# A two-block transformer kernel: batch 0's steps and the last tail's orders moved, row statistics of two tiles by ScalarE

**Trace summary.** How to read it: one execution, slowest core, us unless ns; L and a number is a source line. 1 busy time by engine, 2 the same in 40 slices (tenths; PEclk the granted TensorE clock), 3 DMA queues, 4 the chain that set the end, 5 groups by cost and what they waited for, 6 DMA issues and landing times.

```text
span 1259.7 us, 19573 instructions
## 1 busy us (share of the span) xinstructions
PE 1194.1 (95%) x6591; PEld 865.0 (69%) x6591; DVE 727.2 (58%) x1488; ACT 525.0 (42%) x1198; POOL 488.9 (39%) x542
## 2 busy tenths in 40 slices
PE   7999999999999999999999999999899999999980
PEld 4667777667877766877776687777566666666650
DVE  7967655787778678687868866555522222222220
ACT  5964231786322379522247843222323333233320
POOL 1432234461233537033353602221455555555530
PEclk9999999999999999999999999999999999999995
DMA  8012321004233000422300023625799999999747
GB/s 300 4 70 78 137 104 35 2 2 145 88 123 118 22 1 35 146 107 101 107 1 1 35 105 144 224 98 200 258 289 355 349 353 363 345 357 349 187 59 142
DMA packets 45922, 187.04 MB, mean 148 GB/s; under 512 B 6732, under 2 KB 9804, under 8 KB 31380
## 3 DMA queue, kind: packets, MB, share of 16 engines
q1 hardware_dynamic: 30980, 146.18, 30.8%
q0 software_dynamic: 14864, 39.85, 13.9%
HBM read 155.31 MB, written 34.90 MB: 151 GB/s over the span
## 4 chain that ended last, share of the span: by engine, by line
PE 77%; DVE 9%; ACT 7%; issue 3%; POOL 2%; DMA 0%; DVEq 0%; POOLq 0%
PE PS L2704 14%; PE PS L2098 11%; PE PS L2100 11%; PE PS L2099 11%; PE PS L2720 4%; ACT P L910 4%; PE PS L2724 3%; PE PS L2188 3%; PE PS L2207 2%; DVE NM L1483 2%; PE PS L2694 2%; PE PS L2506 1%; PE PS L2507 1%; PE PS L2117 1%; PE PS L2713 1%
## 5 line engine op out<-in xcount | busy, mean ns | idle before, releaser
L2704 PE MATMUL PS<-WE,XGT 128*128 128x384 f32 x512 | 192.7, 499 | 1.5 <-ACT XGT L1195 0.8
L723 POOL CAST HH<-HID 128x512 fp32r<-128x512 f32 x44 | 37.5, 852 | 320.0 <-DVE HID L1887 296.7
L1042 ACT ACTIVATE WHI<-WRAW 128x1280 fp32r<-128x1280 f32 x44 | 56.0, 1272 | 239.6 <-DMA WRAW<-in_ffn 239.6
L2098 PE MATMUL PS<-XTH,WHI 128*128 128x512 f32 x352 | 140.7, 400 | 0.0
L2100 PE MATMUL PS<-XTH,WLO 128*128 128x512 f32 x352 | 138.2, 393 | 0.0
L2099 PE MATMUL PS<-XTL,WHI 128*128 128x512 f32 x352 | 138.0, 392 | 0.0
L910 ACT ACTIVATE P<-PS,NM 128x512 f32<-128x512 f32 (+3 forms) x256 | 131.8, 536 | 13.3 <-DVE NM L1483 13.1
L2704 PEld LDWEIGHTS PS<-WE,XGT 128*128 128x128 f32 x512 | 87.1, 190 | 56.7 <-issue 22.5
L2079 DVE COPY HMT<-PS 128x256 f32<-128x256 f32 x64 | 27.2, 425 | 163.7 <-PE PS L2713 163.7
L1483 DVE TENSOR_REDUCE NM<-PS 128x2 f32<-128x1024 f32 (+4 forms) x104 | 99.6, 971 | 29.9 <-PE PS L2107 29.2
L2188 PE MATMUL PS<-ident,P 128*128 128x128 f32 x640 | 94.5, 279 | 6.6 <-ACT P L910 3.4
(11 more groups left out here) (342 smaller groups left out, 2742.9 us busy)
## 6 DMA issues: line engine op xcount, KB each, us to landing
WE<-in_we SPq DMA_DIRECT2D x64, 1152.0 KB
WRAW<-in_ffn SPq DMA_DIRECT2D x44, 1060.0 KB, 4.9
acc<-HN SPq DMA_DIRECT2D x17, 256.0 KB, 6.7
out<-X SPq DMA_DIRECT2D x4, 1024.0 KB, 4.9
out<-acc POOLq DMA_DIRECT2D x1, 4096.0 KB, 22.9
hx<-HN SPq DMA_DIRECT2D x3, 1152.0 KB, 4.5
XIN<-in_x SPq DMA_DIRECT2D x3, 1024.0 KB, 5.4
CTX<-in_ctx SPq DMA_DIRECT2D x4, 256.0 KB, 2.8
```

What stands on the lines that cost most here:

```text
L1042: act.activation(WHI[slot][:, 0:WD], WRAW[slot][:, 0:WD], ACT.Copy).then_inc(S["wg_hi"], 1)
L2098: pe.matmul(dst, a[0], b_[0], start=first, stop=False, **kw)
L2704: mm = pe.matmul(bank(2 + s % 2, 0, 2 * F1), XGT[s % 2][:, k, :], WE[s][:, k * 2 * F1:(k + 1) * 2 * F1], start=(k == 0), stop=(k == KC - 1))
```

**Timings so far.**

- time of three runs, median (lowest to highest): 1262.13 us (1261.84 to 1263.73)
- the profiled execution: time, its span: 1261.52 us, 1259.7 us
- mean granted TensorE clock: 0.985 of full
- PE busy: 1194.1 us, 95% of the span
- DVE, ACT, POOL busy: 727.2 us (58%), 525.0 us (42%), 488.9 us (39%)
- chain that ended last, by engine: PE 77%, DVE 9%, ACT 7%, issue 3%, POOL 2%

**Computes.**

```python
x = x + attention(layernorm(x), ctx)       # 16 heads, 4 key heads, causal, rotary, RMS norms
x = x + ffn_lora(layernorm(x))             # dense 512 -> 1376 -> 512 plus ranks of 8 experts, top 2
x = x + softmax(norm(similarity(layernorm(x), ctx)))   # a 512 x 512 map per batch
x = x + experts(layernorm(x))              # 64 experts, top 8 of them for each token, 512 -> 192 -> 512
```

**Change tried.**

- **Start:** 36 and 1 unread matmuls in place of 38 and 6. `low_keys` comes behind `first_query(0, 1)`.
- **Batch 0, attention:** the maxima of unit 0 of group 0 are two instructions of one head each. The weights are rounded in the order `bd`, first half of `wo`, second half of `wo` (after groups 0, 1, 2), and `ac` after the last group. GpSimd's two subtractions for `wo` wait until `sums_inv` of group 2 is set, and that for `ac` comes last; TensorE waits for it ahead of batch 0's FFN, and for `bd` and `wo` ahead of the projection. In the later batches unit 0's one instruction counts as two.
- **After the attention, batch 0:** `turned_rest` of tile 0 comes ahead of the aggregates of tiles 2 and 3.
- **Last tail:** the statistics of tiles 2 and 3 are made by ScalarE in two passes: `row_mean` (Identity scaled by -1/512, accumulated: the negative mean) and `row_variance` (Square with that as bias, accumulated). VectorE drops two `stats_x3` and half of the aggregates, and has one more small operation for the variances and one more for the shifts. `exp_y(3)` comes ahead of `turned(1)`. In `last_list` the matmul of `SLOTS` goes behind `positions`, and the unread matmuls are 0, 9, 2 and 17.
- **Experts:** `gathered_T(1)` stands in the middle of `expert_in(0)`, and ScalarE's copy for expert 1 ahead of `expert_silu(0, 0)`.

The diff, cut to what is spoken of:

```diff
@@ -58,7 +58,7 @@
 AHEAD = 8
-FILL = (38, 6)
+FILL = (36, 1)
 BY_ACT = set("stack_sb_a p_ready ring_a e_ready out_sb oT_last_hi xT4_sb lgt_exp ctxT_sb kv_act kv_row wg_hi wd_hi xn_ready "
@@ -388,7 +390,12 @@
     MU, GP = len(MAX_UNITS), NT * HPG
-    SPLIT_UNIT, MAXIMA = 4, MU + 1
+    SPLIT_UNITS = (0, 4)
+    MAXIMA = MU + len(SPLIT_UNITS)
+
+    def maxima_until(gi, i, part):
+
+        return 1 + MAXIMA * gi + i + sum(u < i for u in SPLIT_UNITS) + 1 + part
@@ -601,7 +608,7 @@
             sp.dma_start(rows(hidden_rows, NT)[:, 0:2, :], HN[:, 0:2, 0:C]).then_inc(S["hx_stored"], 16)
-            sp.wait_ge(pool_parts, 3 + 2)
+            sp.wait_ge(pool_parts, 4 + 2)
             alone(sp, "sp")
@@ -758,11 +765,17 @@
                 split_output(0, g - 2)
-            for i, (low, raw, high) in enumerate(((bdL, bd_raw, bdH), (acL, ac_raw, acH), (woL, wo_raw, woH))):
+
+            def weights_low(i, low, raw, high):
+
                 pool.wait_ge(setup_act, SPLITS + i + 1)
-                whole = (slice(None),) * len(low.shape)
-                pool.tensor_tensor(low[whole], raw[whole], high[whole], ALU.subtract).then_inc(pool_parts, 1)
+                pool.tensor_tensor(low, raw, high, ALU.subtract).then_inc(pool_parts, 1)
+            weights_low(0, bdL[:, :], bd_raw[:, :], bdH[:, :])
+            pool.wait_ge(S["sums_inv"], 1 + G - 1)
+            for i, ks in ((1, slice(0, 2)), (2, slice(2, KC))):
+                weights_low(i, woL[:, ks, :], wo_raw[:, ks, :], woH[:, ks, :])
             split_output(0, G - 2)
+            weights_low(3, acL[:, :, :], ac_raw[:, :, :], acH[:, :, :])
             first_norm(0)
@@ -888,9 +901,9 @@
                     act.wait_ge(setup_loaded, SETUP_LOADED)
-                high, raw = ((bdH, bd_raw), (acH, ac_raw), (woH, wo_raw))[i]
-                whole = (slice(None),) * len(high.shape)
-                act.activation(high[whole], raw[whole], ACT.Copy).then_inc(setup_act, 1)
+                high, raw = ((bdH[:, :], bd_raw[:, :]), (woH[:, 0:2, :], wo_raw[:, 0:2, :]),
+                             (woH[:, 2:KC, :], wo_raw[:, 2:KC, :]), (acH[:, :, :], ac_raw[:, :, :]))[i]
+                act.activation(high, raw, ACT.Copy).then_inc(setup_act, 1)
@@ -902,10 +915,10 @@
                 t, n0, nh, at, width = MAX_UNITS[i]
-                act.wait_ge(S["s_max"], 1 + MAXIMA * gi + (i + 2 if i > SPLIT_UNIT else i + 1))
+                act.wait_ge(S["s_max"], maxima_until(gi, i, 0))
                 for n in range(n0, n0 + nh):
-                    if i == SPLIT_UNIT and n == HPG // 2:
-                        act.wait_ge(S["s_max"], 1 + MAXIMA * gi + i + 2)
+                    if i in SPLIT_UNITS and n == n0 + nh // 2:
+                        act.wait_ge(S["s_max"], maxima_until(gi, i, 1))
                     c0, c = at + (n - n0) * width, t * HPG + n
@@ -1000,6 +1013,8 @@
                 unload(G - 1)
+                if not tail:
+                    weights_high(G - 1)
                 if tail:
@@ -1146,14 +1161,30 @@
                                    ACT.Copy).then_inc(S["xT4_sb"], 1)
+
+                def row_mean(t):
+
+                    act.wait_ge(S["x3_ready"], 1 + NT * b + t + 1)
+                    act.activation(UNREAD[t - 2][:, :], X[:, t, :], ACT.Identity, scale=-1.0 / C,
+                                   accum_out=row_stats[:, t - 2:t - 1]).then_inc(setup_act, 1)
+
+                def row_variance(t):
+
+                    act.wait_ge(setup_act, SPLITS + 4 + 2 * t - 3)
+                    act.activation(UNREAD[4 - 2 * (t - 2) - 2][:, :], X[:, t, :], ACT.Square, bias=row_stats[:, t - 2:t - 1],
+                                   accum_out=row_stats[:, t:t + 1]).then_inc(setup_act, 1)
                 exp_y(0)
...
                 exp_y(2)
+                exp_y(3)
                 turned(1)
-                exp_y(3)
                 turned(2)
+                row_mean(2)
                 turned(3)
+                row_variance(2)
+                row_mean(3)
+                row_variance(3)
@@ -1208,8 +1239,8 @@
             gathered_T(0, 0)
+            gathered_T(1, 1)
             expert_silu(0, 0)
-            gathered_T(1, 1)
@@ -1384,8 +1415,8 @@
             first_query(0, 0)
+            first_query(0, 1)
             low_keys()
-            first_query(0, 1)
             for n in range(HPG):
@@ -1538,9 +1569,12 @@
                     x2(b, 3)
-                maximum(0, 0)
                 if tail:
+                    maximum(0, 0)
                     x2(b, 0)
+                else:
+                    maximum(0, 0, 0)
+                    maximum(0, 0, 1)
                 maximum(0, 1)
@@ -1769,6 +1803,13 @@
+            def turned_rest(b, t):
+
+                dve.wait_ge(S["xT_hi"], 1 + NT * b + t + 1)
+                sl = slice(t * P, (t + 1) * P)
+                sig(dve.tensor_tensor(XTL[:, :, sl], bank(TURNED_BANK[t]).rearrange("p (k q) -> p k q", k=KC),
+                                      XTH[:, :, sl], ALU.subtract), "xT_lo", NT * b + t + 1)
+
             def after_attention(a):
@@ -1789,17 +1830,15 @@
                 x1(3)
-                step.need(stats_x1(3))
+                second = stats_x1(3)
+                if a == 0:
+                    turned_rest(0, 0)
+                step.need(second)
                 aggregate(2, 4)
...
                 last = b == B - 1
-                def turned_rest(t):
-                    dve.wait_ge(S["xT_hi"], 1 + NT * b + t + 1)
-                    sl = slice(t * P, (t + 1) * P)
-                    sig(dve.tensor_tensor(XTL[:, :, sl], bank(TURNED_BANK[t]).rearrange("p (k q) -> p k q", k=KC),
-                                          XTH[:, :, sl], ALU.subtract), "xT_lo", NT * b + t + 1)
@@ -1826,20 +1865,21 @@
                     wg_rest(0, 0)
-                turned_rest(0)
-                if b == 0:
-                    turned_rest(1)
+                if b > 0:
+                    turned_rest(b, 0)
+                else:
+                    turned_rest(b, 1)
                 shifts(b, 2, 2, 4)
                 if b > 0:
-                    turned_rest(1)
+                    turned_rest(b, 1)
                 else:
...
                 wg_begin(1, 1)
-                turned_rest(2)
+                turned_rest(b, 2)
                 wg_part(1, 0, WB1 // 2)
-                turned_rest(3)
+                turned_rest(b, 3)
                 if b > 0:
@@ -2016,20 +2056,24 @@
                 chosen(0, top(0))
-                stats_x3(b, 2)
-                chosen(1, top(1))
-                chosen(2, top(2))
+                second, third = top(1), top(2)
+                chosen(1, second)
+                chosen(2, third)
                 step.need(chosen(3, top(3)))
                 sig(dve.tensor_scalar(MK[:, :, :], SR[:, :, :], 0.5 * ABSENT, None, ALU.is_lt), "mk_ready", b + 1)
-                step.need(stats_x3(b, 3))
-                aggregate()
-                variances(b, 6, EPS_LN)
+                aggregate(0, 2)
+                step(dve.tensor_scalar(sm[0][:, 0:2], MV[:, 0:2, 1], EPS_LN, None, ALU.add))
                 step(dve.tensor_scalar(AT[:, :, :], SR[:, :, :], 0.5 * ABSENT, FAR, ALU.is_ge, ALU.mult))
+                dve.wait_ge(setup_act, SPLITS + 4 + 4)
+                sig(dve.tensor_scalar(sm[0][:, 2:NT], row_stats[:, 2:4], 1.0 / C, EPS_LN, ALU.mult, ALU.add), "norm_in",
+                    NORMS * b + 6)
                 positions(b, 1)
...
                 inverse_root(b, 6)
-                dve.scalar_tensor_tensor(out=sm[4][:, :], in0=MV[:, :, 0], scalar=-1.0, in1=sm[1][:, :], op0=ALU.mult,
-                                         op1=ALU.mult).then_inc(S["shift_ready"], 1)
+                step.post(dve.scalar_tensor_tensor(out=sm[4][:, 0:2], in0=MV[:, 0:2, 0], scalar=-1.0, in1=sm[1][:, 0:2],
+                                                   op0=ALU.mult, op1=ALU.mult))
+                dve.tensor_tensor(sm[4][:, 2:NT], row_stats[:, 0:2], sm[1][:, 2:NT],
+                                  ALU.mult).then_inc(S["shift_ready"], 1)
                 dve.scalar_tensor_tensor(out=nmx[:, :], in0=t8[:, :, 0], scalar=-1.0, in1=sm[1][:, :], op0=ALU.mult,
@@ -2438,15 +2482,14 @@
                 b = B - 1
-                pe.wait_ge(S["pair_out"], 1 + 2 * b)
-                pe.matmul(bank(0), ident[:, :], SLOTS[:, :], start=True, stop=False, skip_group_check=True)
                 pe.wait_ge(S["pos_taken"], 1 + b)
...
                               skip_group_check=True)
-                keep_clock(3, 2)
                 positions(b, 1)
-                keep_clock(3, 16)
+                pe.wait_ge(S["pair_out"], 1 + 2 * b)
+                pe.matmul(bank(0), ident[:, :], SLOTS[:, :], start=True, stop=False, skip_group_check=True)
+                keep_clock(3, 9)
                 for t in range(NT):
@@ -2460,7 +2503,7 @@
                 mm.then_inc(S["list_ps"], 1)
-                keep_clock(3, 22)
+                keep_clock(3, 17)
```

(9 more changed lines are left out.)

**After the run.** The edit hardly moved the run time (-0.14%).

The changed kernel takes **1260.59 us** (median of 20 runs, 1259.68 to 1261.42) against 1261.88 (20 runs, 1261.0 to 1264.81) beside it on the same chip: ratio 0.9986, 95% interval 0.998 to 0.9992. Forecast were 3.5 us off the time; 1.3 came. The span of the profiled execution goes from 1259.7 to 1259.2.

A forecast was written before the change was run, and what follows sets the result against it. TensorE was taken to bound nearly every slice, so gains count only where it waits. Terms 0.6 + 0.85 + 0 + 0.9 + 0.75 + 0.4 = 3.5 us gave a median of 1258.6, range 1256.9 to 1261.2.

The forecast's parts named there:

- Start, 0.6: Start of batch 0: fewer fillers and later `low_keys` bring the first maximum earlier, 0.6 us won, bounds 0 and 1.2.
- End of group 2, 0.85: Batch 0's attention: the spreading copy no longer waits for GpSimd's subtraction, 0.85 us won, bounds 0.5 and 1.8.
- After the attention of batch 0, 0: Behind batch 0's attention: `turned_rest` moves ahead but aggregates come later, 0 us, bounds -0.3 and 0.3.
- Those stretches start earlier as a whole by what is won ahead of them: Batches 0 to 3's FFNs and the experts: nothing changes there, so they pass on all that is won earlier.
- Last tail, 0.9: Last `x3` to `IDX`: VectorE sheds two statistics and half an aggregate, 0.9 us won, bounds 0.3 and 1.4.
- the 0.97 that the sum removes: Last tail behind the mask: 0.69 of statistics, 0.15 of a wait and 0.13 of aggregates go from VectorE.
- The wait for GpSimd's power: Last tail: with `AT` ahead of GpSimd's power, VectorE waits 0.3 us for it.
- Fillers, 0.75: Ahead of expert 0: five unread matmuls fewer free TensorE before the gathered rows, 0.75 us won, bounds 0 and 0.9.
- the first rival: A low-clock stretch moves onto expert 0's matmuls or the start's transposes: 1.7 of 3.5 us lost, 1260.4, chance 0.12.
- Expert 0, 0.4: Experts 0 and 1: expert 1 starts earlier, but SiLU's table load comes later; 0.4 us won, bounds 0 and 0.9.
- the change does little of what it says: Rival: ScalarE's row passes end late or the later first stack takes the start's gain; about 1260.1, chance 0.15.
- the range's upper end: Whole kernel: 1261.2 us, for the clock case and the little case with a second term gone.

The follow-up runs named there:

- fillers_back: The changed kernel with `last_list` as in the kernel before (old order, 2, 16, 2 and 22 unread matmuls): 1261.25 us, ratio 0.9996 to the kernel before.
- tail_only: The kernel before with only the edits of the last tail, last list and expert 0: 1259.73 us, ratio 0.9987 to the kernel before.
- batch0_only: The kernel before with only the edits of batch 0: 1261.70 us, ratio 1.0 to the kernel before.
- silu_ahead: The changed kernel with one small unread SiLU in ScalarE's idle time ahead of expert 0: 1259.98 us, ratio 0.9982 to the kernel before.

**Why the prediction was right in its range and wrong in its size.**

**Start, 0.6:** right, 0.63 at `KR`.

**End of group 2, 0.85:** right, 0.89. The maximum waits for TensorE's masks, as said.

**After the attention of batch 0, 0:** right; 1.44 stands at the projections of tile 2, where 0.6 and 0.85 had been won.

**"Those stretches start earlier as a whole by what is won ahead of them":** this is the sentence that failed. It took batches 1 to 3 as unchanged because their text is. From a lead of 1.81 (launch included) at 208 us it came to -0.22 at 872 us: 0.36 lost at 219, 0.62 at 430, 0.16 at 536, 0.70 at 568, 0.27 at 643, 0.1 in small pieces, and 0.2 back later. None of these is in a line that the change edits. Late starts of 0.3 us, 128 records apart, and one 16 KB fetch had moved with the count of instructions.

**Last tail, 0.9:** 0.66. The tail begins with a lead of -0.22; the mask (887.91 for 888.11) has 0.20, so 0.42 is won up to there (0.5 forecast), and the first `LOW` (890.91 for 891.35) has 0.44, so 0.24 behind it (0.4 forecast). From the mask to `AT` 0.73 went instead of the 0.97 that the sum removes: the waits around the aggregate stayed. The wait for GpSimd's power is 0.24 (0.3 forecast).

**Fillers, 0.75:** 0 in this profile. The matmuls are five fewer, but ran at half clock until 905.9: the first rival, at another place than it named. It lost 0.66 on the list's matmuls besides. The term's reason was off too. It took the end of the 22 matmuls as set by their number, and `fillers_back` has all 22 over at 904.40, ahead of the rows, at full clock.

**Expert 0, 0.4:** right, 0.36, and the table load stood where it was put.

By the rows the sum is -0.22 at the tail, 0.66 from it, -0.66 for the list's matmuls at half clock and what that delays, and 0.36: about 0.1 to 0.5, and the span is 0.5 shorter. The medians are 1.3 apart. `tail_only`, whose profile has full clock at 900 us, has a span 2.2 shorter and 1.8 in the medians. What one execution's clock does is as large as the difference, and I leave it at that. Of the rivals, "the change does little of what it says" gave the right time, 1260.1, for a wrong reason: the row passes were done before VectorE asked, no table load stood ahead of Square, and the start's gain came. And that 1260.59 lies in the range is luck in part: the range's upper end was made for the clock and for a weak change, and what batches 1 to 3 took back is in none of its terms.

The Trainium skill ("Runtime: NRT & Kernel Launch", "Instruction fetch mechanics") has instructions streamed in 16 KB blocks of 256 by each engine's own queue, and the crossing of a block "mostly hidden". The trace agrees for TensorE: 16 KB, 254 to 257 of its records apart. Behind the late starts of GpSimd and VectorE it shows 8 KB instead, 128 records apart, and the measurement decides. In the kernel before the crossings are mostly hidden; in the changed one those that weren't and the fetch inside a store took all that batch 0 had won. With that rule taken at its word the sum would have stayed 3.5.

**What to carry to other kernels.**

A gain upstream is not a gain at the end when the instruction count changes with it: compare the two traces instruction by instruction, see at which places the lead falls, and number the records there. If late starts lie a fixed count apart (128 here), take out or add an instruction in slack on that engine before judging the edit. For edits of under 0.3%, test each half alone, and once with the count levelled.

**What the runs showed of the hardware.**

- GpSimd and VectorE start one record in 128 about 0.25 to 0.3 us late where no other wait hides it: 0.47 instead of 0.18 behind a cast, 0.22 of "issue" in a run of 0.1 us operations. An 8 KB fetch of instructions begins 0.6 to 0.9 us behind. Two instructions more moved this and, with a port collision behind it, cost 1.0 us of lead in batches 1 to 3.
- The 16 KB fetches stand 254 to 257 of TensorE's records apart on average.
- A 16 KB fetch that begins in the first microsecond of a 1152 KB store comes with a store of 5.6 to 6.2 us (eight profiles) instead of 4.5 or 4.6 (six), and with 5.3 to 5.9 instead of 4.9 to 5.2 for the 1060 KB load behind it.
- The row passes with Square, between exponentials, needed no table load; the move of the table for SiLU costs 1.30 here (910.70 to 912.00), as in the earlier trace rows.
- Half-clock stretches moved between executions of one code: 24.0 to 27.4 us in the kernel before, none in batch 0 in the profile after, 22.3 to 25.7 in `batch0_only` and 18.0 to 21.4 in `silu_ahead`, which cost that one 1.1 us of lead.
